# Eighty-two more identity matmuls that nothing reads, at forty places of TensorE's order

### Which function is being tuned?

```python
def layer0(x, ctx):                     # 16 heads of 8
    q = ln(x)
    x = x + mha(q, q)                   # self-attention
    x = x + mha(ln(x), ln(ctx))         # first cross-attention
    h = ln(x)
    idx, g = top2(h @ rw.T + rb); g = softmax(g)
    return x + sum_k g_k * expert[idx_k](h)          # 8 experts, 128 -> 512 -> 128

def layer1(x, ctx):
    x = ln(x + attn(x, x, causal=True))
    x = ln(x + attn(x, ctx))
    return ln(moe(x))                   # top 2 of the softmax over 8 experts
```

### What does the change do?

20 identity matmuls stand among the maxima of the first pass (14 single ones behind maxima, 6 ahead of its `mt`), 44 ahead of twelve steps of the first cross-attention, and 18, in pairs, among the maxima of the second layer's self-attention. Nothing else moves. A `fill` now waits for the copy (`oev`) of each item whose last `av` stands before it, where it waited for each `oev` that stands before it; for the old places that is the same number.

```diff
-    qproj 0 1 1; max 0 0 1 *6; max 0 0 0 *16; max 0 0 1; mcols 0 0 0; max 0 0 1; mt 0 0 0; ...
+    qproj 0 1 1; max 0 0 1 *6; max 0 0 0 *4; fill 1; max 0 0 0; fill 1; max 0 0 0; fill 1; ...
+    max 0 0 0; fill 1; max 0 0 0; fill 1; max 0 0 1; fill 1; mcols 0 0 0; max 0 0 1; fill 6;
+    mt 0 0 0; ...
...
-    otr 0 1 1; mt 1 0 0; resid 1 0; mcols 1 0 1; aturn 0 1; cvproj 0; mt 1 0 1; oproj 0 1; watt 2; unit 1 0 0 *2;
-    unit 1 0 1; av 1 0 0; oev 1 0 0; unit 1 0 1; norma caq 1; normb caq 1; normc caq 1; turn caq 1; otr 1 0 0;
-    qproj 1 1 0; qproj 1 1 1; ...
+    otr 0 1 1; fill 3; mt 1 0 0; resid 1 0; mcols 1 0 1; fill 3;
+    aturn 0 1; cvproj 0; fill 3; mt 1 0 1; fill 2; oproj 0 1; watt 2; fill 3; unit 1 0 0 *2; unit 1 0 1; av 1 0 0;
+    oev 1 0 0; unit 1 0 1; norma caq 1; normb caq 1; normc caq 1; fill 8; turn caq 1; otr 1 0 0; fill 4; qproj 1 1 0;
...
+    max 1 1 1 *2; fill 4; mt 1 1 0; fill 2; oproj 1 0; resid 1 1; mcols 1 1 1; norma moe 0; unit 1 1 0; fill 3;
+    mt 1 1 1; unit 1 1 0; unit 1 1 1 *2; av 1 1 0; oev 1 1 0; normb moe 0; normc moe 0; fill 6; turn moe 0;
+    turn ctx1; otr 1 1 0; av 1 1 1; oev 1 1 1; otr 1 1 1; fill 3; route 0 0; fc1 0 0; ...
...
-    max 2 0 0 *10; max 2 0 1; mcols 2 0 0; max 2 0 1; mt 2 0 0; kproj 2 1 1; max 2 0 1 *2; unit 2 0 0 *2;
-    max 2 0 1 *6; wload *3; ...
+    max 2 0 0; fill 2; max 2 0 0 *2; fill 2; max 2 0 0 *2; fill 2;
+    max 2 0 0 *2; fill 2; max 2 0 0 *2; fill 2; max 2 0 0; max 2 0 1; fill 2; mcols 2 0 0; max 2 0 1; mt 2 0 0;
+    kproj 2 1 1; max 2 0 1; fill 2; max 2 0 1; unit 2 0 0 *2; max 2 0 1; fill 2; max 2 0 1 *2; fill 2; max 2 0 1 *3;
+    wload *3; ...
...
-OEVS_BEFORE = {s: sum(o[0] == "oev" for o in PLAN[:i]) for i, s in enumerate(PLAN) if s[0] == "fill"}
+ITEMS_ENDED = {s: sum(o[0] == "av" and o[-1] == n_av(o[1]) - 1 for o in PLAN[:i]) for i, s in enumerate(PLAN) if s[0] == "fill"}
...
-                    if OEVS_BEFORE[s]:
-                        pe.wait_ge(o_ready, OEVS_BEFORE[s])
+                    if ITEMS_ENDED[s]:
+                        pe.wait_ge(o_ready, ITEMS_ENDED[s])
                     for _ in range(s[1]):
                         pe.matmul(ps_fill[:, :], ident_r[:, :], ident_r[:, :].unsqueeze(1).to_broadcast([128, 2, 128]),
                                   start=True, stop=True)
```

More of the change, by code:

```diff
@@ L95 @@
     turn ctx; kproj 0 0 0; qproj 0 1 0; kproj 0 1 1; maskr; qproj 0 0 0; ckproj 0; vproj 0; kproj 0 0 1; qproj 0 0 1;
[L96 to L104, removed]
@@ L105 @@
-    unit 0 1 1 *2; av 0 1 0; unit 0 1 1; av 0 1 0; oev 0 1 0; wsplit *2; unit 0 1 1; normc caq 0; turn caq 0;
-    unit 0 1 1; otr 0 1 0; av 0 1 1; qproj 1 0 0; qproj 1 0 1; unit 0 1 1 *2; av 0 1 1; max 1 0 0 *2; wsplit *2;
-    unit 0 1 1; qzero; max 1 0 0 *2; mcols 1 0 0; av 0 1 1; max 1 0 1 *2; av 0 1 1; oev 0 1 1; max 1 0 1 *2;
-    otr 0 1 1; mt 1 0 0; resid 1 0; mcols 1 0 1; aturn 0 1; cvproj 0; mt 1 0 1; oproj 0 1; watt 2; unit 1 0 0 *2;
-    unit 1 0 1; av 1 0 0; oev 1 0 0; unit 1 0 1; norma caq 1; normb caq 1; normc caq 1; turn caq 1; otr 1 0 0;
@@ L120 @@
[L120 to L124, removed]
@@ L125 @@
-    oev 3 0 1; otr 3 0 0; otr 3 0 1; fill 4; aturn 3 0; fill 3; oproj 3 0; norma ln2; normb ln2; normc ln2;
-    resid 4 0; fill 20; turn ln2; fill 4; route 1 0; rsoft 1 0; fc1 1 0 *2; rgate 1 0; fc1 1 0 *2; fc2 1 0 *2;
-    fc1 1 0 *2; fc2 1 0; fc1 1 0; gturn 1 0; fc2 1 0 *2; gbias 1 0; fc1 1 0; fc2 1 0 *3; norma ln3; normb ln3; final
+    qproj 0 1 1; max 0 0 1 *6; max 0 0 0 *4; fill 1; max 0 0 0; fill 1; max 0 0 0; fill 1; max 0 0 0; fill 1;
+    max 0 0 0; fill 1; max 0 0 0; fill 1; max 0 0 0; fill 1; max 0 0 0; fill 1; max 0 0 0; fill 1; max 0 0 0; fill 1;
@@ new lines @@
+    max 0 0 0; fill 1; max 0 0 0; fill 1; max 0 0 0; fill 1; max 0 0 1; fill 1; mcols 0 0 0; max 0 0 1; fill 6;
+    mt 0 0 0; max 0 1 0 *2; unit 0 0 0; max 0 0 1 *2; unit 0 0 0; max 0 0 1 *2; unit 0 0 0; max 0 0 1; unit 0 0 0;
+    max 0 1 0 *2; unit 0 0 0; max 0 1 0; max 0 0 1; av 0 0 0; max 0 0 1 *2; unit 0 0 0; max 0 1 0; mcols 0 0 1;
+    unit 0 0 0; max 0 1 0 *2; av 0 0 0; mt 0 0 1; unit 0 0 0; max 0 1 0 *2; av 0 0 0; max 0 1 0; unit 0 0 1;
+    max 0 1 1; max 0 1 0; unit 0 0 1; max 0 1 0; max 0 1 1; unit 0 0 1; max 0 1 0; av 0 0 0; max 0 1 0; oev 0 0 0;
@@ new lines @@
+    max 0 1 0; unit 0 0 1; max 0 1 1; unit 0 0 1; mcols 0 1 0; max 0 1 1; av 0 0 1; max 0 1 1 *2; unit 0 0 1;
+    mt 0 1 0; max 0 1 1; unit 0 0 1; max 0 1 1; unit 0 0 1; max 0 1 1; av 0 0 1; max 0 1 1; unit 0 1 0 *2;
+    max 0 1 1 *3; av 0 0 1; max 0 1 1; unit 0 1 0; max 0 1 1 *2; unit 0 1 0; otr 0 0 0; mcols 0 1 1; av 0 0 1;
+    oev 0 0 1; unit 0 1 0 *2; wsplit; otr 0 0 1; av 0 1 0; aturn 0 0; mt 0 1 1; unit 0 1 0 *2; wsplit; oproj 0 0;
+    norma caq 0; normb caq 0; wsplit *2; av 0 1 0; unit 0 1 1 *2; av 0 1 0; unit 0 1 1; av 0 1 0; oev 0 1 0;
@@ new lines @@
+    wsplit *2; unit 0 1 1; normc caq 0; turn caq 0; unit 0 1 1; otr 0 1 0; av 0 1 1; qproj 1 0 0; qproj 1 0 1;
+    unit 0 1 1 *2; av 0 1 1; max 1 0 0 *2; wsplit *2; unit 0 1 1; qzero; max 1 0 0 *2; mcols 1 0 0; av 0 1 1;
+    max 1 0 1 *2; av 0 1 1; oev 0 1 1; max 1 0 1 *2; otr 0 1 1; fill 3; mt 1 0 0; resid 1 0; mcols 1 0 1; fill 3;
+    aturn 0 1; cvproj 0; fill 3; mt 1 0 1; fill 2; oproj 0 1; watt 2; fill 3; unit 1 0 0 *2; unit 1 0 1; av 1 0 0;
+    oev 1 0 0; unit 1 0 1; norma caq 1; normb caq 1; normc caq 1; fill 8; turn caq 1; otr 1 0 0; fill 4; qproj 1 1 0;
@@ new lines @@
+    qproj 1 1 1; av 1 0 1; oev 1 0 1; otr 1 0 1; max 1 1 1; max 1 1 0 *4; max 1 1 1; aturn 1 0; mcols 1 1 0;
+    max 1 1 1 *2; fill 4; mt 1 1 0; fill 2; oproj 1 0; resid 1 1; mcols 1 1 1; norma moe 0; unit 1 1 0; fill 3;
+    mt 1 1 1; unit 1 1 0; unit 1 1 1 *2; av 1 1 0; oev 1 1 0; normb moe 0; normc moe 0; fill 6; turn moe 0;
+    turn ctx1; otr 1 1 0; av 1 1 1; oev 1 1 1; otr 1 1 1; fill 3; route 0 0; fc1 0 0; rgate 0 0; aturn 1 1;
+    fc1 0 0 *2; oproj 1 1; norma moe 1; gturn 0 0; fc2 0 0 *2; normb moe 1; normc moe 1; fc1 0 0 *2; fc2 0 0 *2;
@@ new lines @@
+    fc1 0 0 *2; turn moe 1; fc2 0 0; watt 3; fc2 0 0; fc1 0 0; fc1 0 1; route 0 1; gbias 0 0; fc2 0 0; rgate 0 1;
+    fc1 0 1; fc2 0 0; fc1 0 1; wload; fc2 0 1; resid 2 0; turn x1 0; fc2 0 1; qproj 2 0 1; kproj 2 1 0; fc1 0 1;
+    kproj 2 0 0; fc1 0 1; max 2 0 1; gturn 0 1; fc1 0 1; max 2 0 1; qproj 2 0 0; fc1 0 1; fc2 0 1 *3; max 2 0 0;
+    fc2 0 1; max 2 0 0 *2; fc1 0 1; max 2 0 0; fc2 0 1 *2; gbias 0 1; wload; max 2 0 1; wload *3; max 2 0 1;
+    turn x1 1; max 2 0 0 *2; kproj 2 0 1; max 2 0 0; fill 2; max 2 0 0 *2; fill 2; max 2 0 0 *2; fill 2;
@@ new lines @@
+    max 2 0 0 *2; fill 2; max 2 0 0 *2; fill 2; max 2 0 0; max 2 0 1; fill 2; mcols 2 0 0; max 2 0 1; mt 2 0 0;
+    kproj 2 1 1; max 2 0 1; fill 2; max 2 0 1; unit 2 0 0 *2; max 2 0 1; fill 2; max 2 0 1 *2; fill 2; max 2 0 1 *3;
+    wload *3; max 2 0 1 *2; mcols 2 0 1; cvproj 1; unit 2 0 0 *2; mt 2 0 1; vproj 2; ckproj 1; unit 2 0 1 *2;
+    av 2 0 0; unit 2 0 1; av 2 0 0; oev 2 0 0; unit 2 0 1; av 2 0 1 *2; oev 2 0 1; otr 2 0 0; otr 2 0 1; fill 4;
+    aturn 2 0; fill 3; oproj 2 0; norma ln1; normb ln1; normc ln1; resid 3 0; fill 20; turn ln1; fill 4; qproj 3 0 0;
@@ new lines @@
+    fill 10; max 3 0 0 *2; mcols 3 0 0; fill 7; mt 3 0 0; qproj 3 0 1; unit 3 0 0 *2; fill 4; max 3 0 1 *2;
+    mcols 3 0 1; av 3 0 0; oev 3 0 0; fill 2; mt 3 0 1; fill 3; unit 3 0 1 *2; fill 5; av 3 0 1; oev 3 0 1;
+    otr 3 0 0; otr 3 0 1; fill 4; aturn 3 0; fill 3; oproj 3 0; norma ln2; normb ln2; normc ln2; resid 4 0; fill 20;
+    turn ln2; fill 4; route 1 0; rsoft 1 0; fc1 1 0 *2; rgate 1 0; fc1 1 0 *2; fc2 1 0 *2; fc1 1 0 *2; fc2 1 0;
+    fc1 1 0; gturn 1 0; fc2 1 0 *2; gbias 1 0; fc1 1 0; fc2 1 0 *3; norma ln3; normb ln3; final
```

### What does the profiler show before the change?

How to read it: one execution, slowest core, us unless ns; L and a number is a source line. 1 busy time by engine, 2 the same in 40 slices (tenths; PEclk the granted TensorE clock), 3 DMA queues, 4 the chain that set the end, 5 groups by cost and what they waited for, 6 DMA issues and landing times. The chain is left out here.

```text
span 259.8 us, 4863 instructions; the slowest of 8 cores (257.2 to 259.8 us)
## 1 busy us (share of the span) xinstructions
PE 226.0 (87%) x1784; PEld 183.5 (71%) x1784; DVE 158.7 (61%) x520; ACT 129.9 (50%) x245; POOL 44.7 (17%) x67
## 2 busy tenths in 40 slices
PE   5694898999999987888999999999689986886891
PEld 5592445766776755566899999999578775665791
DVE  5564998899866397585451345574689434445225
ACT  2185001657778837347965575912217821416950
POOL 2099777700000031001000100000000421001000
PEclk9998555799999999979999999999979999999997
DMA  6913765400000003000200132832000000000000
GB/s 125 292 69 82 171 220 197 140 3 0 4 0 3 0 5 101 0 0 4 69 34 1 44 120 83 221 104 81 1 0 3 0 3 0 3 0 3 3 0 10
DMA packets 7391, 14.28 MB, mean 55 GB/s; under 512 B 883, under 2 KB 1736, under 8 KB 7368
## 3 DMA queue, kind: packets, MB, share of 16 engines
q1 hardware_dynamic: 7368, 13.97, 18.4%
HBM read 12.86 MB, written 0.07 MB: 50 GB/s over the span
## 5 line engine op out<-in xcount | busy, mean ns | idle before, releaser
L522 ACT ACTIVATE P<-ps_sc 128x1024 f32<-128x1024 f32 (+2 forms) x46 | 43.6, 985 | 39.1 <-PE ps_sc L706 38.9
L945 DVE TENSOR_REDUCE m_raw<-ps_ring 128x1 f32<-128x512 f32 (+1 forms) x96 | 52.4, 594 | 6.8 <-PE ps_ring L637 3.6
L532 ACT ACTIVATE P<-ps_sc,cols 128x256 f32<-128x256 f32 (+1 forms) x96 | 33.5, 450 | 22.5 <-PE ps_sc L808 19.4
L821 PE MATMUL ps_ring<-w,P 128*128 128x128 f32 x320 | 38.2, 275 | 0.0
L821 PEld LDWEIGHTS ps_ring<-w,P 128*128 128x128 f32 x320 | 36.9, 192 | 0.2
L637 PE MATMUL ps_ring<-k_m,q 128*128 128x512 f32 x64 | 30.2, 576 | 4.4 <-DVE q L902 4.3
L1073 DVE SCALAR_TENSOR_TENSOR x<-ps_ring,comb,x 128x128 f32<-128x128 f32 x39 | 12.2, 347 | 28.8 <-PE ps_ring L821 27.3
L479 ACT ACTIVATE hi_part<-ps_ring,cols 128x256 fp32r<-128x256 f32 (+2 forms) x40 | 17.9, 523 | 18.3 <-PE ps_ring L586 9.1
L637 PEld LDWEIGHTS ps_ring<-k_m,q 128*128 128x128 f32 x64 | 14.4, 241 | 14.6 <-issue 7.1
L706 PEld LDWEIGHTS ps_sc<-q,k_m 128*128 128x128 f32 x128 | 19.6, 203 | 3.8 <-ACT P L522 1.0
L706 PE MATMUL ps_sc<-q,k_m 128*128 128x256 f32 x128 | 21.9, 302 | 0.0
(11 more groups left out here) (152 smaller groups left out, 368.4 us busy)
## 6 DMA issues: line engine op xcount, KB each, us to landing
w<-in_w SPq DMA_DIRECT2D x24, 256.0 KB, 3.3
watt<-in_watt SPq DMA_DIRECT2D x4, 512.0 KB, 5.6
w_raw<-in_w SPq DMA_DIRECT2D x8, 256.0 KB, 3.2
k_m<-k_st SPq DMA_DIRECT2D x8, 128.0 KB, 2.4
rows<-in_rows SPq DMA_DIRECT2D x1, 896.0 KB, 9.1
watt<-in_watt SPq DMA_DIRECT2D x4, 128.0 KB, 5.4
w_raw<-in_mask SPq DMA_DIRECT2D x2, 256.0 KB, 9.4
x<-in_x SPq DMA_DIRECT2D x1, 256.0 KB, 2.8
```

The lines of the kernel that those rows point to most:

```text
L522: act.activation(P[t % PRING][0:p, :, 0:w], ps_sc[t % 2][0:p, :, 0:w], ACT.Exp, scale=float(HD) ** -0.5, **hidden_keys).then_inc(wide_done, 1)
L532: ins = act.activation(dst, src, ACT.Gelu, bias=col(COL_B1 + (L * E + e) * NC + c))
L821: ins = pe.matmul(bank[:, i * 128:(i + 1) * 128], hidden(P[t % PRING], L, c)[:, i * 128:(i + 1) * 128], w, start=c == 0, stop=c == NC - 1)
L945: dve.tensor_reduce(m_raw[i % 2][:, t, g, j:j + 1], bank[:, 0:S if a == 0 else S // HALVES], AX.X, ALU.max).then_inc(bank_done, 1)
```

### What were the times without the change?

| what | value |
|---|---|
| median of 3 runs | 261.81 us (261.35 to 262.05) |
| the profiled execution | 261.62 us |
| its span, slowest core (core 4) | 259.8 us |
| spans of cores 0 to 7 | 259.7, 259.1, 259.4, 258.7, 259.8, 257.2, 257.3, 258.2 us |
| mean granted clock of cores 0 to 7 | 0.941, 0.948, 0.959, 0.946, 0.935, 0.953, 0.959, 0.953 |
| busy share, core 4 | PE 87%, PEld 71%, DVE 61%, ACT 50%, POOL 17% |

### What happened to the run time?

The edit cost 0.75% of the run time.

The changed kernel takes 263.48 us (median of 5 executions, 262.73 to 264.57), against 261.81 us for the kernel before. The ratio is 1.0075, with a 95% interval of 1.0053 to 1.0097: it is slower. The ratio is worked out from the single executions, so it isn't quite the quotient of the two medians (1.0064). The 82 matmuls stand at 36 places; the forty of the title is too high.

A forecast was written before the change was run, and what follows sets the result against it. VectorE's reductions were taken to bound the first pass, then TensorE until the cross-attention. For the slowest core -2.0 + 0.3 + 1.7 - 1.5 - 0.3 = -1.8 us gave 260.0 us, range 257.6 to 262.6.

The forecast's parts named there:

- First pass, forecast -2.0 and +0.3 us: First pass: single identity matmuls behind maxima raise the clock before the first units, -2.0 us, less 0.3 for slowed maxima.
- The 0.3 us for slower maxima: First pass: cost of maxima slowed by identity matmuls before the clock rises, +0.3 us.
- Cross-attention, forecast +1.7 us: Cross-attention: 44 matmuls are 5 us of work, most falling into waits; those ahead of ready steps cost +1.7 us.
- a share in 1.1 us: Cross-attention: matmuls ahead of both output projections, the experts' transposes, the first unit and the router add about 1.1 us together.
- The falls of the clock go, forecast -1.5 us for the slowest core: Cross-attention and experts: if the clock's falls go, slow cores gain 1 to 2.4 us; -1.5 entered the sum.
- The other fall that I counted on: Core 0, 60 us bound by TensorE: mean granted clock 0.96, put at 2.4 us to gain.
- Second layer, forecast -0.3 us: Second layer: the change was counted as a gain of 0.3 us.
- The way to the other side: Clock falls again before the units and in the cross-attention; matmuls cost 1.7 us and up to 1 more: 263.8 us; slower 0.15.

### Why was the prediction wrong?

**The main cause.** The kernel is slower because of the 44 identity matmuls in the cross-attention, which stand ahead of steps that were ready or nearly so. From the self-attention's last addition to x to the router's first operation they add 2.4 us at full clock (22.7 to 25.1 us), which is more than the first pass gives back (1.4 us). With them alone the ratio to the kernel before is 1.0113 (medians 264.59 and 261.46 us); with the whole change but for them the ratio is 0.9996. Three of the twelve steps, 17 matmuls ahead of two transposes of normalised x and of the router, bring 1.5 of the 2.4 us and by themselves give a ratio of 1.0059. The prediction had this term too small and, beside it, two others with no effect or the opposite one: that the clock would stop falling, and that the second layer would gain.

**First pass, forecast -2.0 and +0.3 us: the mechanism is right, the size somewhat high.** The clock is at 1.00 where it was 0.50, the reductions keep their pace, and the first units are paid at full speed. From the first maximum to the self-attention's last addition to x 69.6 us pass in the changed kernel, where it was 71.2. Over all profiled cores the median is 69.6 with these matmuls (40 cores) and 71.0 without (24 cores), so -1.4 us is a better figure than -1.6. The forecast took from core 4 that the clock returned some 5 us into the units (4.9 there); on the other seven it returned 2.2 to 4.0 us after the first unit's start, so fewer rounds stood to gain. The 0.3 us for slower maxima didn't show: the first item's take 13.9 us before and 14.0 after. With these 20 matmuls alone the ratio is 0.9966 (medians 260.67 and 261.46 us), so less than the whole 1.4 us reaches the time of the slowest core in the median.

**Cross-attention, forecast +1.7 us: mis-sized.** It is +2.4 us, and more where the clock is low. The eight ahead of the first pair of transposes of normalised x (xhat) were put at 0.6 us and take 1.05; the transposes start 1.48 us behind xhat, where it was 0.15. The six ahead of the second pair had only a share in 1.1 us, put for five steps with 16 matmuls together. The forecast left out what an identity matmul itself waits for: it writes beside the output of `av` and so waits for ScalarE's copy of that. The second transposes start 1.18 us after xhat was there, where it was 0.15. With one matmul in place of the six it is still 0.59. From the Trainium skill, page "TensorE: Matmul & The Clock Gate", section "Wait — 56ns, not 53.3ns?", an estimate of 109 ns at 2.4 GHz and 213 ns at 1.2 GHz follows for 256 columns, start to start; at half clock the trace agrees (four in 0.85 us), and at full clock it shows more, four in 0.47 us and eight in 1.05 us up to the transposes behind them (0.118 and 0.131 us each), so the measurement decides.

**The falls of the clock go, forecast -1.5 us for the slowest core: this step failed.** They don't go. On the slowest core the clock falls near 109 us as before, and for as long. Over one profiled execution of each kernel the clock falls to half in the cross-attention on 27 of 40 cores of kernels with identity matmuls there and on 11 of 24 without. There was a place without them: between the matmuls ahead of the second half's query projection and those ahead of its transposed maxima 7.6 to 8.8 us pass without an identity matmul, and in the four kernels with nine or twelve of the steps all 23 falls begin there. What a fall costs is more with them: with four and two of them on the path, the part from the second half's negated maxima to the next output projection takes up to 3.5 us in place of 2.1, where it took 2.2 in place of 1.7 in the kernel before.

The other fall that I counted on, 0.96 over the experts on core 0, was not of that kind. It was on cores 0 to 3 alone, and core 0 had it three times, in the stages of 136 to 142, 158 to 164 and 170 to 176 us: granted 0.81 in those that lie wholly in it, between the two levels, while TensorE was busy for all of them. From the router to the last expert's addition core 0 took 61.5 us and cores 4 to 7, which had none of it, 60.0: it cost 1.5 us and not 2.4. It is absent in every other profile, also in those of the two kernels that have no identity matmul in the cross-attention. So no run shows that the matmuls took it away, and core 4 without it was as slow (259.8 us against 259.7).

**Second layer, forecast -0.3 us: this step failed too.** The 18 matmuls lengthen the stretch from the last expert to the second layer's first negated maxima from 9.4 to 9.7 us and the next item by 0.17, and the fall there came on 13 of 32 cores with them and on 15 of 32 without. Where it falls the stretch takes 11.1 us with them and 10.2 without. That they cost is shown core by core; how much of the median they cost is not, since the two ratios (0.9996 with them, 0.9966 without, each with the first pass's 20) have intervals that overlap.

**The sum again.** From these stretches at full clock an estimate is -1.4 + 2.4 + 0.3 + 0.2 = +1.5 us, with nothing for falls that stay; the medians differ by 1.7.

**The way to the other side** was put at 263.8 us with 0.15 for slower. That it comes near the measured 263.48 is in part luck. Its cross-attention half is what happened, at a higher cost; its other half, a clock that falls again before the units and takes the first pass's gain, is absent in the changed kernel's profile and was seen on two of eight cores with the first pass's matmuls alone.

What stays open is why the clock falls near 108 us on some cores and not on others with nearly the same work. Whether identity matmuls in the stretch where the falls begin, among the maxima of the second half, would hold the clock isn't shown: no kernel with them there was tried.

### What carries over to other kernels?

A matmul that keeps the clock up must stand behind work, in a wait that is known to last longer, and not ahead of a step: where another engine sets the pace at every step, as in maxima of 0.5 us, a single one cost nothing, and ahead of a transpose that was ready each cost 0.13 us and everything that it waits for itself. Look also for the longest stretch without such matmuls: here every fall of the cross-attention in a kernel with nine or twelve such steps began in it. Count the stage's time and not its clock: the mean granted clock of the slowest core rose from 0.935 to 0.970 while the kernel became slower. If such matmuls don't prevent a fall, each takes 0.21 us in it in place of 0.12.

### What did the runs show of the hardware?

- With one product of 512 columns and one identity matmul in turn, at 0.64 us a step, the clock was at 1.00 by 36 us on all eight cores of the kernel with the first pass's matmuls alone, each time after the first of them (at 30.8 to 32.0 us). In the kernel before seven of the eight were at 0.50 beyond 40 us. In the changed kernel too all eight had 1.00 by 36 us, but on two it rose before the first identity matmul.
- The busy share doesn't tell a fall in advance. In 104 to 108 us PE is busy for 3.22 of 4 us on core 4 of the changed kernel and for 3.19 on core 0, both at 1.00; then the clock falls on core 4 (0.61 in 108 to 112, PE 3.97 busy) and not on core 0 (1.00, PE 4.00 busy). In the 8 us ahead of the falls near 108 us TensorE stood idle for 1.01 us at a time at most.
- Stages without a fall repeat closely from kernel to kernel. The cross stretch's lowest core is 22.7 us in all three kernels that leave it as it was, so 0.1 us could be read from single cores, where the executions of one kernel spread over 1.3 to 3.4 us.
